# Bias operands of the messages at 128 rows, and their three matmuls in one block

**Profiler page.** How to read it: one execution, slowest core, us unless ns; L and a number is a source line. 1 busy time by engine, 2 the same in 40 slices (tenths; PEclk the granted TensorE clock), 3 DMA queues, 4 the chain that set the end, 5 groups by cost and what they waited for, 6 DMA issues and landing times.

```text
span 313.2 us, 5275 instructions
## 1 busy us (share of the span) xinstructions
PE 291.0 (93%) x1880; PEld 255.6 (82%) x1880; DVE 229.7 (73%) x471; ACT 177.7 (57%) x336; POOL 87.2 (28%) x158
## 2 busy tenths in 40 slices
PE   0597899999999999999999999999999999999991
PEld 0367898799978998799978998799978998799870
DVE  3497976696796876696786976696786976686455
ACT  2848566556556566566556476466565476461342
POOL 4805320262205520162205520162205520130000
PEclk9999999999999999999999999999999999999997
DMA  6600030007000430007000430007000420012001
GB/s 229 266 8 0 9 130 2 0 18 252 1 3 0 136 134 1 2 6 257 8 0 2 134 136 0 4 6 256 8 0 2 135 69 0 0 48 89 2 0 67
DMA packets 6509, 18.96 MB, mean 61 GB/s; under 512 B 850, under 2 KB 980, under 8 KB 6356
## 3 DMA queue, kind: packets, MB, share of 16 engines
q1 hardware_dynamic: 6336, 18.62, 17.7%
q10 hardware_dynamic: 148, 0.01, 0.0%
HBM read 14.43 MB, written 4.19 MB: 59 GB/s over the span
## 4 chain that ended last, share of the span: by engine, by line
PE 87%; DVE 5%; ACT 4%; POOL 2%; DMA 1%; issue 1%; POOLq 0%; DVEq 0%
PE ps L792 23%; PE ps L794 23%; PE ps L793 23%; PE ps L824 7%; PE ps L856 4%; PE ps L822 3%; PE ps L801 2%; ACT hn L373 2%; DVE wt_lo L572 2%; POOL rstd L266 1%; DVE stats L551 1%; PE ps L835 1%; DMA xin<-x_nm 1%; PE ps L846 1%; DVE mv L558 0%
## 5 line engine op out<-in xcount | busy, mean ns | idle before, releaser
L792 PE MATMUL ps<-v_hi,wt_hi 128*128 128x256 f32 x320 | 93.5, 292 | 1.6 <-issue 1.4
L794 PE MATMUL ps<-v_hi,wt_lo 128*128 128x256 f32 x320 | 90.7, 284 | 0.0
L793 PE MATMUL ps<-v_lo,wt_hi 128*128 128x256 f32 x320 | 90.4, 282 | 0.0
L792 PEld LDWEIGHTS ps<-v_hi,wt_hi 128*128 128x128 f32 x320 | 60.9, 190 | 3.0 <-issue 2.1
L793 PEld LDWEIGHTS ps<-v_lo,wt_hi 128*128 128x128 f32 x320 | 61.1, 191 | 0.3
L794 PEld LDWEIGHTS ps<-v_hi,wt_lo 128*128 128x128 f32 x320 | 60.9, 190 | 0.0
L373 ACT ACTIVATE hn<-xin,nmr,rstd 128x128 f32<-128x128 f32 x64 | 25.6, 483 | 21.4 <-POOL nmr L268 21.4
L332 POOL COPY hg<-hf 128x512 f32<-128x512 f32 x16 | 19.4, 1218 | 51.6 <-ACT hf L384 51.6
L307 POOL CAST slots<-s_sb 128x48 fp32r<-128x48 f32 x8 | 1.8, 227 | 106.4 <-ACT s_sb L433 106.4
L792 PE MATMUL ps<-h_hi,wt_hi 128*128 128x512 f32 x64 | 26.2, 409 | 0.7 <-DVE h_lo L579 0.7
L794 PE MATMUL ps<-h_hi,wt_lo 128*128 128x512 f32 x64 | 25.8, 403 | 0.0
(11 more groups left out here) (118 smaller groups left out, 650.1 us busy)
## 6 DMA issues: line engine op xcount, KB each, us to landing
mask<-adj_t SPq DMA_DIRECT2D x8, 512.0 KB, 3.3
xt<-x_t SPq DMA_DIRECT2D x8, 512.0 KB, 4.1
out<-gate SPq DMA_DIRECT2D x16, 256.0 KB, 4.1
xin<-x_nm SPq DMA_DIRECT2D x7, 512.0 KB, 3.3
w<-w_conv SPq DMA_DIRECT2D x1, 1088.0 KB, 7.1
gate<-w_gate SPq DMA_DIRECT2D x1, 576.0 KB, 8.0
xin<-x_nm SPq DMA_DIRECT2D x2, 256.0 KB, 3.0
w_a<-w_in SPq DMA_DIRECT2D x1, 130.0 KB, 3.4
```

Source lines behind the costliest of these rows:

```text
L792: pe.matmul(dst, wt_hi[:, blk, :], hi, start=start, stop=False)
L793: pe.matmul(dst, wt_hi[:, blk, :], lo, start=False, stop=False)
L794: return pe.matmul(dst, wt_lo[:, blk, :], hi, start=False, stop=stop)
```

**Old kernel.**

- median of three runs: 315.68 us (314.97 to 315.72)
- profiled execution, its own time / its span: 315.06 / 313.2 us
- TensorE matmul busy: 291.0 us (93%)
- VectorE, ScalarE, GpSimd busy: 229.7, 177.7, 87.2 us
- mean granted TensorE clock: 0.993
- share of TensorE in the chain that ended last: 87%

**Computes.**

```python
h = relu(layernorm(x))                     # x: 64 graphs x 128 nodes x 128 features, fp32
h1 = relu(bn(conv1d(h, conv1_w, k=1)));  x_conv = relu(bn(conv1d(h1, conv2_w, k=17)) + h)
s = h @ w_se.T + b_se                      # 3 numbers a node
A = exp(-dist(s, s)) * adj
msg = relu(h @ w_msg.T + b_msg)            # the messages
x_nmp = A @ msg
gi = concat(x_conv, x_nmp) @ w_ih.T + b_ih;  gh = h @ w_hh.T + b_hh
r, z = sigmoid(gi_r + gh_r), sigmoid(gi_z + gh_z)
out = x + (1 - z) * tanh(gi_n + r * gh_n) + z * h
```

**Patch.**

`row` and `ones` become 128 rows high. GpSimd's memsets already cover the whole of both, so all rows but 0 and 32 are zero. The three bias matmuls, each in its own bank, are issued first, and then the sixteen fp32 matmuls.

```diff
-        row = sb("row", [33, 3 * MW], F32R)
-        ones = sb("ones", [33, P], F32R)
+
+        row = sb("row", [P, 3 * MW], F32R)
+        ones = sb("ones", [P, P], F32R)
...
-                for k in range(3):
-                    count = min(3, GB - 3 * k)
+                counts = (3, 3, 2)
+                for k, count in enumerate(counts):
                     pe.matmul(ps[:, k, 0:count * MW], ones[:], row[:, 0:count * MW], start=True, stop=False)
+                for k, count in enumerate(counts):
                     for i in range(count):
                         last = pe.matmul(ps[:, k, i * MW:(i + 1) * MW], hg[:, 3 * k + i, :], w_a[:, P:P + MW],
                                          start=False, stop=i == count - 1)
```

**Effect.** New time over old: 0.971, so faster.

The kernel with the change takes 306.01 us in the median of six runs (305.08 to 307.54), the kernel before 315.62 us beside it (314.97 to 316.34). The ratio is 0.971, with a 95% interval of 0.969 to 0.973: 9.6 us less, where 8.6 had been forecast. The profiled execution has a span of 303.4 us, against 313.2.

What follows compares the result with a forecast made beforehand. TensorE, busy 291.0 of 313.2 us, was taken to set the time. Saving 1.05 us a pass, 7.3 over seven, plus 1.3 in the first pass gave 315.7 - 8.6 = 307.1 us, range 305.8 to 310.0.

Steps and rivals of the forecast that it cites:

- TensorE sets the time, so what it saves is saved: Whole kernel: TensorE is busy 291.0 of 313.2 us with few waits for data; what is off its path does not count.
- It is the height that costs time, not the change of type: At the bias matmuls, the 33-row height drains the array on entry (0.10 us) and exit (0.19 and 0.09).
- the case in which only the order helps: At the three bias matmuls of a pass: height does not matter, two of three breaks go, about 309.8 us.
- The size of a pass's saving: Stretch around the messages: 3.38 us before, 2.33 at full height in one block, so 1.05 us less a pass.
- the price of the sixteen fp32 matmuls in one block: Message matmuls behind the biases, at full height: 16 x 0.115 = 1.84 us a pass.
- Its own prices for one break: At each 33-row bias matmul: 0.10 us on entry to the array, 0.19 and 0.09 on exit.
- The biases: Three bias matmuls of a pass, at full height and in one block: 0.18 + 0.18 + 0.13 us.
- The first pass: At half speed, 17.57 to about 23.8 us before; needs 4.7 us, so 1.5 less, counted as 1.3.
- The discount that I took because other engines might not follow: First pass: 1.5 us saved counted as 1.3, since ScalarE waited 4.07 us, then fed VectorE, which idled 2.04.
- The wait behind the change stays small: Behind the messages: the VectorE result later gate matmuls need ends at 55.67, before the messages; what follows moves with them.
- The fear that ScalarE's normalization would hold up the transposes in later passes: Later passes: normalization chain has no slack, each saved microsecond returns as a wait at the transposes, 315.3 us.
- Zeros cost nothing: Bias operands: zeros and taller memsets cost TensorE nothing, as a matmul's time goes by columns.

**Why the prediction was right in its mechanism, and where it fell short.**

The main cause of the gain is the height of the bias operands. With 33 rows each of the three bias matmuls of a pass forced TensorE out of its full-height work and back, which cost 0.39 us each time; at 128 rows this is gone. With the height changed alone, and the order of the kernel before, the kernel took 306.64 us against 315.42. The stretch around the messages, from the start of the last gate matmul ahead of them to the start of the first behind them, was 3.61 us before; it was 2.43 us with the full change and the same 2.43 us with the height alone.

**TensorE sets the time, so what it saves is saved.** Right. The span fell by 9.8 us, and seven steady stretches that are 1.18 us shorter (8.3) plus 1.5 in the first pass give 9.8.

**It is the height that costs time, not the change of type.** This was argued from the gathers (the matmuls of A and the messages), fp32 matmuls at full height that followed fp32r ones without a gap. It was right: with the order alone and 33 rows kept, the kernel took 309.30 us, and with the height alone 306.64. The forecast had put the case in which only the order helps at about 309.8 us. Of the two, the order added nothing measurable to the height in the steady part: 34.18 us a pass with both, 34.17 with the height alone. It helps only where the height is low, by making one trip of three (2.82 us in place of 3.61). The Trainium skill states in "TensorEngine Tiling (Array Packing)", Key Properties, that changing the tiling mode drains TensorE, and under Available Configurations it has a mode of 64 rows and one of 128. The runs agree: operands of 65 rows left the stretch at 2.44 us and operands of 64 rows made it 2.82. The traces show these times and not a mode.

**The size of a pass's saving was too small: 1.05 us forecast, 1.18 measured.** The step that failed is the price of the sixteen fp32 matmuls in one block, taken as 16 x 0.115 = 1.84 us. From the first one's start to the start of the gate matmul behind them they took 55.60 to 57.31, 1.71 us. The gathers of 128 columns had given 0.11 a turn, and a little was added for 132 columns. By their single starts in the trace fifteen turns of the sixteen are 0.112 us each; sixteen such would be 1.80 us, so the addition was 0.04 us too much in all. The other 0.09 us is a matter of where the reading ends. The first fp32r matmul behind fp32 ones starts some 0.08 us early and then holds as much longer:

```profile
57.31 0.48 PE L793 MATMUL ps<-n_hi,wt_hi 128*128 128x512 f32 x1
57.63 0.40 PE L794 MATMUL ps<-n_lo,wt_hi 128*128 128x512 f32 x1
57.87 0.39 PE L795 MATMUL ps<-n_hi,wt_lo 128*128 128x512 f32 x1
```

Its turn is 0.32 us and the next one's 0.24. The kernel before has the same at 60.02 us (60.02 to 60.33, then 60.57). So the forecast set a stretch read to that early start against one that was added up without it. Its own prices for one break, 0.10 on entry and 0.19 and 0.09 on exit, make 1.14 for three, close to what was measured. Over seven passes the 0.13 us are 0.9 of the missing 1.2 us in the profiled spans. The biases were right: 0.49 us forecast and 0.49 measured (55.11 to 55.60).

**The first pass: 1.3 us forecast, about 1.5 measured.** From its first bias matmul to the first matmul of the convolution it took 17.57 to 25.19 us before and 17.51 to 23.66 after, so 7.62 against 6.15. The discount that I took because other engines might not follow was not needed: TensorE's next gather began at 39.44 before and at 37.91 after, the same 1.5 us. TensorE now waits there 1.7 us for `slots`, GpSimd's distance operands, which had been 0.2, but behind it the wait of 1.1 us for `rows`, ScalarE's copy of them, is gone. That the whole 1.5 us came through is in part luck. With the height alone the same part of the first pass was as short (17.35 to 23.49 us), but TensorE then waited 3.0 us for `slots`, the granted clock fell to 0.50 behind that wait, and the second gather began at 41.99 us: 0.7 us earlier than before (42.65), where the full change has 1.5 (41.12). These 0.7 and the seven stretches of 1.18 make the 8.9 us by which its profiled span is shorter.

**The wait behind the change stays small.** Right. The fear that ScalarE's normalization would hold up the transposes in later passes did not come true: TensorE's waits for its result `hn` are 10.9 us in two places before and after, 10.5 of them in one wait at the start. VectorE's wait behind the messages, in the first pass at full pace, only shrank, from 2.67 us to 1.50.

**Zeros cost nothing.** Right. The bias matmuls stream as many columns as before, and the median weight load took 183 ns at 33 rows and 188 at 128. The Trainium skill says in "TensorE: Matmul & The Clock Gate", LDWEIGHTS, that a load's time depends on the columns and not on the contraction size. These two numbers agree with it to 5 ns.

**What to carry to other kernels.**

Where a low operand (33 and 64 rows were measured) stands in a stream of full-height matmuls, read the weight load's row behind it: if it begins with its own matmul and not under the one ahead, the trip costs more than the small matmul itself (0.39 us here, against 0.18 for a bias of 396 columns). Padding the operands with zeros to more than 64 rows removes it at no price on TensorE, and here it removed 2.8% of the time. If the operand can't be padded, put all low matmuls together, which pays the trip once: with the order alone changed the kernel took 309.30 us against 315.42.

One low place is left in each pass of the changed kernel, the eight distance matmuls of 16 rows. The first of them starts 0.20 us behind a matmul whose turn is otherwise 0.12 (65.47 to 65.67 us). It looks like the same entry; what it costs was not tried.

**What the runs showed of the hardware that was not expected.**

- The border is sharp and lies between 64 and 65 rows. With the three biases together the stretch is 2.82 us for 33 and for 64 rows, 2.44 and 2.43 for 65 and for 128. The 64 rows rest on one execution, which shows 2.82 us in the first such stretch and in the last. Sixty-three missing rows cost nothing, sixty-four cost 0.39 us.
- The granted clock of the first pass differs between the profiled executions. In four of them TensorE waited long for GpSimd's `slots` (3.0 us with the height or the order alone, 4.1 with 65 rows, 4.5 with 64), and around the end of that wait the clock column fell to 0.50, the 1.2 GHz level, for some microseconds. In the other two it waited 0.2 us (before) and 1.7 us (after), and the column stayed at 1.00. For 65 rows, in stretches of 2 us (length, busy us of each engine, granted clock, DMA share, GB/s):

```profile
26.00:28.00 2.00, 0.38 (x2) 0.38 (x3) 2.00 (x4) 2.00 (x5) 1.42 (x3) 0.89 0.00 0
28.00:30.00 2.00, 2.00 (x11) 2.00 (x10) 2.00 (x5) 2.00 (x5) 0.00 (x0) 0.50 0.00 0
30.00:32.00 2.00, 2.00 (x19) 1.79 (x18) 2.00 (x9) 1.03 (x4) 0.00 (x0) 0.76 0.01 4
```

- In the kernel after, the first messages ran at half the pace although the clock column shows 1.00 there; in the kernel with 65 rows they ran at full pace at the same point. The sixteen fp32 matmuls of the first pass, after and then with 65 rows:

```profile
18.55 3.73 PE L826 MATMUL ps<-w_a,hg 128*128 128x132 f32 x16
```

```profile
18.16 1.97 PE L826 MATMUL ps<-w_a,hg 128*128 128x132 f32 x16
```

The column can't be trusted at the start. A trace's list of clock levels begins only with its first entry, and ahead of that the column prints 1.00. The first entry is full speed, at 26.5 us in the kernel after, and there the pace changes within a row of equal matmuls, from 0.21 us a turn to 0.12:

```profile
26.14 0.41 PE L795 MATMUL ps<-v_hi,wt_lo 128*128 128x256 f32 x1
26.35 0.36 PE L793 MATMUL ps<-v_hi,wt_hi 128*128 128x256 f32 x1
26.55 0.28 PE L794 MATMUL ps<-v_lo,wt_hi 128*128 128x256 f32 x1
26.67 0.29 PE L795 MATMUL ps<-v_hi,wt_lo 128*128 128x256 f32 x1
```

The same matmuls take 0.21 us a turn in the kernel with 65 rows just ahead of 30 us, where the column shows 0.50. So the first messages of the kernel after ran at the 1.2 GHz level. The first entry lies at 29.1 us in the kernel before, at 22.1 and 23.6 with the height and the order alone, and at 17.3 and 17.1 with 65 and 64 rows, just ahead of their messages. Why it comes at another time in each was not tried.

The kernels that met the clock's fall gained less in the first pass than the full change: the second gather began at 41.12 us after, at 41.22 with 65 rows, 41.21 with 64, 41.99 with the height alone and 42.87 with the order alone, against 42.65 before. Executions of one kernel differ as much: the six of the kernel after run from 305.08 to 307.54 us, and the two slowest have the lowest mean granted clock (0.981, the others 0.989 to 0.994). So the medians 306.01, 306.64 and 306.75 of kernels that agree in the steady part do not rank them.
